# Decoder layer in float32 on one core: the order of ScalarE's copies and exponentials in even steps, and the order of VectorE's work at the end of a step

### Which function is being tuned?

```python
x = layernorm(x + self_attention(x))        # 16 heads of 64, relative position bias, over 64 keys
x = layernorm(x + local_attention(x, ctx))  # 16 heads of 8, windows of 32 with look-back, causal mask
x = layernorm(x + expert_ffn(x))            # one of 8 experts per sequence, chosen by its last token

# the second attention
sim = einsum('bnid,bnjd->bnij', bq * d ** -0.5, bk)
sim = where(causal & valid & kmask, sim, finfo.min)
out = einsum('bnij,bnjd->bnid', softmax(sim), bv)
```

### Which lines change?

ScalarE: in even steps `exp1(t+1, 0)` stood between `at` and the two `pt2` copies; it now stands behind them, as it did in odd steps. VectorE: the statistics of x2 (`bn_stats`) stay between the two halves of `mask2`, but the aggregation and the addition of epsilon come behind the second half, and `norm2` comes last, behind `value_block`. The calls behind the loop keep their order.

```diff
@@ scalar, step
-                if nxt and not odd:
-                    exp1(t + 1, 0)
                 if prev:
                     pt2_out(t - 1)
-                if nxt and odd:
+                if nxt:
                     exp1(t + 1, 0)
-                if nxt:
                     exp1(t + 1, 1)
@@ vector
-            def variance2(t):
+            def statistics2(t):
                 dve.wait_ge(s["z2_ok"], t + 1)
                 v.bn_stats(st2[:, :], z2[:, :]).then_inc(s["st2_ok"], 1)
+
+            def variance2(t):
                 dve.wait_ge(s["st2_ok"], t + 1)
                 apart(dve, s["wait_apart"])
                 v.bn_aggr(mv2[:, :], st2[:, :]).then_inc(s["mv2_ok"], 1)
@@ vector, step
                 mask2(t, 0)
                 if prev:
-                    variance2(t - 1)
+                    statistics2(t - 1)
                 mask2(t, 1)
                 if prev:
-                    norm2(t - 1)
+                    variance2(t - 1)
                 if nxt:
                     value_block(t + 1, 1 - c)
+                if prev:
+                    norm2(t - 1)
@@ vector, behind the steps
             residual2(NT - 1, 1)
+            statistics2(NT - 1)
             variance2(NT - 1)
```

### What did one profiled run look like?

One profiled execution on the slowest core, in us unless ns is written; L12 is line 12 of the kernel. 1 busy time (PEld: TensorE's weight loads), 2 busy tenths in 40 slices (PEclk: granted clock), 3 DMA queues, 4 the chain that ended last, 5 costly groups with the idle time before them and its releaser, 6 DMA issues.

```text
span 319.2 us, 10448 instructions
## 1 busy us (share of the span) xinstructions
PE 286.9 (90%) x3968; PEld 229.5 (72%) x3968; DVE 242.6 (76%) x669; ACT 193.1 (60%) x417; POOL 103.5 (32%) x164
## 2 busy tenths in 40 slices
PE   6699799999999999999999999999999797999890
PEld 5666677787777777777777777777777576877660
DVE  1477387969796979697969796979697987477585
ACT  3366566666666666666566555665565847698540
POOL 4004223323343334333432343243324132122333
PEclk9799999999999999999999999999999999999997
DMA  7450047000100010001000100010000001522211
GB/s 203 121 137 17 2 138 199 18 2 18 36 17 0 16 33 16 0 16 33 16 0 16 33 16 0 16 33 16 0 16 16 2 0 68 202 77 97 70 45 49
DMA packets 20135, 14.50 MB, mean 45 GB/s; under 512 B 4808, under 2 KB 18128, under 8 KB 20112
## 3 DMA queue, kind: packets, MB, share of 16 engines
q1 hardware_dynamic: 19568, 13.71, 14.2%
q10 hardware_dynamic: 416, 0.29, 0.4%
q0 software_dynamic: 128, 0.20, 0.3%
HBM read 9.45 MB, written 1.06 MB: 33 GB/s over the span
## 4 chain that ended last, share of the span: by engine, by line
PE 50%; DVE 22%; ACT 10%; issue 10%; POOL 3%; DMA 3%; DVEq 1%; ACTq 0%; SPq 0%; POOLq 0%
PE AV L992 8%; PE AV L993 6%; PE AV L994 6%; PE TR L1217 6%; PE SC L1035 5%; PE G L1062 4%; ACT at L414 3%; DVE mx L680 3%; ACT s L341 3%; DMA w<-in_WqT 3%; PE TR L1000 3%; PE TR L1252 2%; DVE s L637 2%; DVE s L685 2%; DVE mx L644 2%
## 5 line engine op out<-in xcount | busy, mean ns | idle before, releaser
L562 POOL TENSOR_TENSOR p<-s,rc 128x512 f32<-128x512 f32 x32 | 33.4, 1042 | 45.5 <-DVE rc L662 45.5
L324 ACT ACTIVATE Y<-AV 128x512 f32<-128x512 f32 x48 | 28.6, 597 | 24.6 <-PE AV L994 23.1
L583 POOL TENSOR_TENSOR rs<-ve,half 128x1 f32<-128x1 f32 x16 | 8.8, 550 | 106.3 <-DVE ve L824 106.3
L1217 PE MATMUL TR<-wo,at 128*64 128x128 f32 x512 | 31.5, 276 | 5.4 <-ACT at L414 5.4
L1217 PEld LDWEIGHTS TR<-wo,at 128*64 128x64 f32 x512 | 27.6, 137 | 9.1 <-ACT at L414 9.1
L1035 PE MATMUL SC<-Y,xts 128*64 128x256 f32 x256 | 31.4, 386 | 2.0 <-DVE s L673 1.3
L992 PE MATMUL AV<-xhi,mhi 128*128 128x256 f32 x96 | 30.0, 313 | 0.0
L993 PE MATMUL AV<-xlo,mhi 128*128 128x256 f32 x96 | 26.9, 280 | 0.0
L994 PE MATMUL AV<-xhi,mlo 128*128 128x256 f32 x96 | 26.8, 279 | 0.0
L328 ACT ACTIVATE V<-AV 128x512 f32<-128x512 f32 x32 | 19.1, 596 | 12.7 <-PE AV L994 12.1
L1035 PEld LDWEIGHTS SC<-Y,xts 128*64 128x64 f32 x256 | 16.8, 136 | 12.3 <-DVE s L673 2.8
(11 more groups left out here) (181 smaller groups left out, 736.6 us busy)
## 6 DMA issues: line engine op xcount, KB each, us to landing
wsel<-w SPq DMA_DIRECT2D x14, 257.0 KB, 2.3
ctxt<-in_ctxT SPq DMA_DIRECT2D x8, 128.0 KB, 2.3
xk<-in_x SPq DMA_DIRECT2D x8, 128.0 KB, 2.1
w<-in_W SPq DMA_DIRECT2D x1, 1024.0 KB
wsel<-in_W2T SPq DMA_DIRECT2D x1, 1024.0 KB
out_x<-x SPq DMA_DIRECT2D x16, 64.0 KB, 1.5
xt_in<-in_xTr SPq DMA_DIRECT2D x7, 128.0 KB, 2.4
xts<-in_xT SPq DMA_DIRECT2D x7, 128.0 KB, 2.3
```

Source lines behind the costliest of these rows:

```text
L324: A(Y[:, :, u, :], y_bank(u).rearrange("p (a t) -> p a t", a=2), ACT.Copy).then_inc(s["y_sb"], 1)
L562: pl.tensor_tensor(p1[:, js, :, :].rearrange("p j b k -> p (j b) k"), s1[:, js, :, :].rearrange("p j b k -> p (j b) k"), rc1[:, js, :].rea ...
L1217: last = mm(TR[b * S:(b + 1) * S, 0, 0:D], at[:, j, b, :], wo[:, j, :], start=(j == 0), stop=(j == J - 1))
```

### What were the times without the change?

| | |
|---|---|
| time, median of 3 runs | 322.47 us (322.45 to 322.47) |
| time of the profiled execution | 320.99 us |
| its span | 319.2 us |
| mean granted TensorE clock | 0.987 |
| busy: TensorE matmul | 286.9 us (90%) |
| busy: VectorE | 242.6 us (76%) |
| busy: ScalarE | 193.1 us (60%) |
| busy: GpSimd | 103.5 us (32%) |

### What did the forecast say?

TensorE was taken to bound the loop. A gain of 4.3 us minus 0.3 us of loss, with VectorE's other effects at zero, took about 4 us off 322.5: 318.4 us, range 316.8 to 320.4.

### Did it help?

Change in run time: -1.1%.

The changed kernel took 318.54 us (318.35 to 318.68) against 322.46 us: ratio 0.9892, 95% interval 0.9871 to 0.9913. It is 1.1% faster, 3.9 us by the medians. The profiled execution has a span of 316.9 us, against 319.2.

A forecast was written before the change was run, and what follows sets the result against it.

The forecast's parts named there:

- the gain: TensorE's six waits in even steps for the second softmax's transposes, 0.72 us each, disappear: 4.3 us.
- the cost of VectorE's part: In even steps, the second mask coming earlier and x2's normalisation coming later were together put at zero.
- the loss in the last steps: In the last step nothing covers x2's later normalisation: about 0.3 us lost.
- The mechanism of the gain: In even steps the two copies (1.06 us) fill ScalarE's idle 1.15 us before the exponential; no new wait follows.
- the earlier mask: VectorE's second mask comes some 0.5 us earlier, freeing the next tile's scores from a 0.21 us wait in even steps.
- a wait for `xlo`: x2's normalisation comes about 0.4 us later, delaying xlo; an even step's first projection unit may wait a little.

### Why was the prediction right, and which of its terms were off?

The forecast was 318.4 us and the measured time 318.54 (its sum, 322.5 minus 4.0, makes 318.5). That the two agree so closely is partly luck: the gain was set too low, the cost of VectorE's part was left out, and the loss in the last steps was set too low. An idle stretch and a later start, which nobody forecast, came on top.

**The mechanism of the gain was right, and it is the main cause of the shorter time: TensorE no longer waits 4.3 us for two copies of ScalarE.** The forecast said that the two copies of the second softmax's transposes, put ahead of the next exponential, would fill time in which ScalarE waited for VectorE's subtraction, so that TensorE would no longer wait for them and nothing would take the wait's place. With ScalarE's order alone the kernel took 316.61 us, 0.9793 of the kernel before (0.9735 to 0.9852; 321.82 us beside it), and the stretch from the first normalisation's input to the queries in an even step fell from 4.57 to 3.57 us. The exponential didn't come later for it: it began 1.10 us behind the start of the `wo` product before and 1.09 in the changed kernel, since it waited for the same subtraction.

**The size of that gain was set too low.** The forecast took 0.72 us per even step, the mean of the idle times that the profile lists. A steady even step gave 1.01 us. Most of the difference is in how the idle time is counted: it begins at the modelled end of the product before, but the next product can begin before that end, as it does in the changed kernel, by 0.18 us. From start to start the two products were 2.75 us apart before the change, and 1.79 after it, a difference of 0.96 us.

**VectorE's part was put at zero, and it cost 0.36 us in each steady pair of steps.** This is the step that failed. The forecast set the earlier mask against a wait for `xlo` and let them cancel. With VectorE's order alone the stretch from the odd step's queries to the input of the next even step's first normalisation rose from 12.02 to 12.37 us, and the span from 319.2 to 320.8 us. The path was another than the forecast named: x2's normalisation ends later, so GpSimd's copy of x2, `xlo` and the `kbd` products (the second attention's keys times a head mask) move back, and the first `kbd` product now begins 0.08 us ahead of the first of VectorE's two subtractions in the second softmax, not 0.47 us. That subtraction takes 1.08 us instead of 0.69, and all of ScalarE's work up to the `wo` product hangs on its end: 3.20 us lie between them in the kernel before and in the changed one. With both parts of the change and the `kbd` products of even steps held back until VectorE had added the bias to the next scores, the subtraction took 0.68 us and 0.24 us of the 0.36 came back; the last 0.1 us was then TensorE's wait for `xlo`, 0.20 us at the first projection unit, which the longer subtraction had hidden. With the copy of x2 put behind `xlo` and `kbd` instead, the kernel took 318.63 us and the stretch 12.30, since the copy itself then ran beside the subtraction (0.86 us) and `xlo` beside the normalisation (0.74 us instead of 0.35).

The Trainium skill, SBUF — State Buffer, section Who interferes with whom, states that a VectorE instruction with two SBUF inputs contends with a GpSimd instruction that reads SBUF, and that `tensor_reduce` on trn2 never does. The traces agree: 0.68 us for the subtraction alone and 1.08 behind `kbd`, but 1.27 us for two maxima with `kbd` beside them and without.

**The last steps cost more than forecast.** The forecast gave 0.3 us for the later normalisation where nothing covers it. From the queries of step 13 to those of step 15 the time rose from 32.85 to 33.28 us, and from there to the end from 42.95 to 43.35: 0.8 us. With VectorE's order alone the two are 33.29 and 43.32 us, with ScalarE's order alone 32.86 and 42.99, so the loss comes from VectorE's order. The waits of x2's transposes for the normalisation grew from 1.3 to 2.0 us and from 0.6 to 0.9.

**In the profiled executions the parts add up.** The queries of step 0 came 0.59 us later; from there to the queries of step 1, where TensorE now has an idle stretch, it took 0.73 us more; the first pair from then on gave 1.06 us and the next five 3.41, and the end took 0.83: 0.59 + 0.73 - 1.06 - 3.41 + 0.83 = -2.32 us of span. The medians differ by 3.9 us, as the profiled execution of the kernel before was 1.5 us faster than its median. Why the start was later stays open. The granted clock in the first 20 us was 0.83 against 0.91 before, but with VectorE's order alone it was 0.83 too, and there the queries of step 0 came at 39.38 us, against 39.41 before and 40.00 in the changed kernel.

The idle stretch appears in the profiled execution of every kernel with ScalarE's new order and in neither of those without it, at an instruction of TensorE that no other engine's signal released. A load of instructions lies differently in the same traces: a 16 KB block on DMA queue 8 starts 9.0 to 9.1 us behind the queries of step 0 in the four kernels with the stretch, 2.5 to 2.8 us before TensorE goes on, and 5.6 and 6.3 us behind them in the two without. That TensorE waits for this block is likely, but no run tests it, and why it comes later stays open.

### What carries over to other kernels?

Where an engine stands idle for one input with ready work behind it in its program, put the ready work first; the gain is read from start to start of the consumer's instructions, not from the listed idle time (here 0.96 us and not 0.79). Before a small operation is moved later, follow its consumers through every engine: a delay of 0.35 us in a normalisation moved GpSimd's multiplications onto a VectorE instruction on the critical path, and cost as much as the delay. GpSimd's work with two inputs is better placed beside a reduction of VectorE than beside an operation with two inputs: here `kbd` made a subtraction 1.08 us long instead of 0.68, and left two maxima at 1.27 us. Here a longer subtraction cost time only where ScalarE waited for it.

### What did the runs show of the hardware?

Where GpSimd's `kbd` products and VectorE's subtractions ran at the same time, they took turns: in an even step of the changed kernel the first `kbd` took 0.62 us, as it does alone, and the second `kbd` and both subtractions 1.06 to 1.09 us each, against 0.61 and 0.68 undisturbed. A VectorE operation with one tensor input was hit as well: x2's normalisation took 0.74 us instead of 0.35 where `xlo` had begun 0.07 us ahead of it, in the kernel with the copy of x2 put behind `xlo` and `kbd`.
